# Statistics of the norms in two batches, and a first feed-forward layer with unrolled stages and pre-scaled, split weights

**Profile.** The page is one execution under the profiler, slowest core; times in us unless marked ns, Lnnn a source line. Parts: engine busy times, 40 slices in busy tenths (PEclk is TensorE's granted clock), DMA queues, the critical chain, the costliest instruction groups (busy, mean ns, idle before and its releaser), DMA issues.

```text
span 2123.5 us, 24133 instructions
## 1 busy us (share of the span) xinstructions
PE 1821.0 (86%) x7976; PEld 1239.4 (58%) x7976; DVE 1233.4 (58%) x2086; ACT 604.7 (28%) x1822; POOL 379.1 (18%) x300
## 2 busy tenths in 40 slices
PE   5999766999999998898599898998989984699879
PEld 2555343676667666345477676776767763455434
DVE  5899865263635356574653635536355475656485
ACT  1455353231313132251221413214132131211121
POOL 0444132201020200000503213032030305000000
PEclk9899888899999999999699999999999996799989
DMA  5000010000000012100011111111111104000000
GB/s 190 0 0 0 9 68 0 1 23 15 22 15 22 15 60 80 55 0 1 13 40 37 52 53 46 40 36 50 56 46 40 36 13 135 26 0 0 0 11 30
DMA packets 21795, 71.01 MB, mean 33 GB/s; under 512 B 3176, under 2 KB 4520, under 8 KB 18552
## 3 DMA queue, kind: packets, MB, share of 16 engines
q1 hardware_dynamic: 17112, 56.39, 7.5%
q0 software_dynamic: 4640, 14.09, 2.4%
HBM read 62.74 MB, written 7.73 MB: 33 GB/s over the span
## 4 chain that ended last, share of the span: by engine, by line
PE 63%; DVE 17%; issue 6%; DVEq 4%; ACT 3%; ACTq 3%; POOL 2%; DMA 1%; POOLq 1%; SPq 0%
PE bank L71 30%; PE bank L1911 7%; PE bank L893 4%; PE bank L1948 4%; PE bank L836 4%; PE bank L1189 3%; DVE slab L1084 2%; PE bank L871 2%; DVE small L424 2%; ACTq L956 2%; DVE small L1076 1%; PE bank L1391 1%; DVEq L431 1%; DVE slab L1107 1%; DVE slab L437 1%
## 5 line engine op out<-in xcount | busy, mean ns | idle before, releaser
L71 PE MATMUL bank<-x_part,x_part 128*128 128x512 f32 (+2 forms) x2176 | 619.8, 405 | 10.1 <-DVE X L1125 10.1
L71 PEld LDWEIGHTS bank<-x_part,x_part 128*128 128x128 f32 (+2 forms) x2176 | 401.7, 188 | 121.9 <-DVE X L1125 22.7
L986 POOL TENSOR_TENSOR x_part<-slab,x_part 128x2048 fp32r<-128x2048 f32 (+5 forms) x50 | 158.1, 3181 | 407.3 <-ACTq L923 406.6
L953 ACT ACTIVATE slab<-bank,small 128x128 f32<-128x128 f32 (+1 forms) x384 | 149.6, 402 | 187.1 <-DVE small L1076 185.9
L71 PE MATMUL bank<-x_part_-4096_65,x_part 128*128 128x512 f32 x512 | 165.3, 401 | 9.3 <-DVE slab L1055 7.6
L893 PE MATMUL bank<-slab 128*96 128x512 f32 (+1 forms) x256 | 129.7, 608 | 47.8 <-DVE slab L1107 47.8
L1911 PE MATMUL bank<-slab 128*128 128x512 f32 (+1 forms) x384 | 150.1, 548 | 0.7 <-ACT slab L1828 0.7
L836 PEld LDWEIGHTS bank<-slab 96*128 96x128 f32 (+1 forms) x1024 | 127.6, 193 | 25.4 <-issue 24.2
L1076 DVE TENSOR_REDUCE small<-bank 128x4 f32<-128x512 f32 (+1 forms) x96 | 83.1, 866 | 96.4 <-PE bank L836 96.4
L836 PE MATMUL bank<-slab 96*128 96x128 f32 (+1 forms) x1024 | 130.9, 276 | 0.0
L71 PE MATMUL bank<-x_part_-4096_49,x_part 128*96 128x512 f32 x384 | 124.6, 399 | 1.7 <-DVE x_part L1031 1.7
(11 more groups left out here) (258 smaller groups left out, 2798.2 us busy)
## 6 DMA issues: line engine op xcount, KB each, us to landing
slab<-in_wq SPq DMA_DIRECT2D x8, 1024.0 KB, 4.8
slab<-in_wo SPq DMA_DIRECT2D x8, 1024.0 KB, 4.8
slab<-in_ctxT SPq DMA_DIRECT2D x2, 2048.0 KB, 7.8
quantised_gate_up<-slab SPq DMA_DIRECT2D x16, 256.0 KB
slab<-in_wq SPq DMA_DIRECT2D x4, 768.0 KB, 4.3
slab<-in_wo SPq DMA_DIRECT2D x4, 768.0 KB, 5.5
X<-in_x SPq DMA_DIRECT2D x2, 1024.0 KB, 6.8
slab<-in_mask SPq DMA_DIRECT2D x1, 2048.0 KB, 10.6
```

What stands on the lines that cost most here:

```text
L71: mm = pe.matmul(to, l, r, start=first and i == 0, stop=last and i == 2)
L953: act.activation(Eb[b % 2][:, at:at + nk], bank[:, 2 * (b % 2) + at // 512, at % 512:at % 512 + nk], ACT.Exp, bias=nm[b % 2][:, h:h + 1], ...
L986: pool.tensor_tensor(low_[0:n], w[0:n], high[0:n].bitcast(F32), ALU.subtract)
```

**Starting point.**

| what | before |
|---|---|
| median of three runs | 2126.49 us (2123.53 to 2126.74) |
| profiled execution | 2125.33 us, span 2123.5 us |
| busy: PE, DVE, ACT, POOL | 1821.0, 1233.4, 604.7, 379.1 us |
| mean granted PE clock | 0.937 |
| 250 to 263 us: PE, DVE, ACT, POOL busy; clock | 7.64, 11.17, 1.44, 0.00; 0.50 |
| 263 to 287 us | 10.72, 8.12, 8.86, 8.71; 0.60 |
| 287 to 318 us | 24.95, 24.15, 20.44, 12.94; 0.94 |
| 318 to 366 us | 27.73, 27.70, 19.43, 10.58; 0.84 |

**Computes.**

```python
x_flat = x.reshape(-1, H).astype(jnp.bfloat16)          # H = 512, 1024 rows
qg, sg = _dynamic_quant(x_flat, inv_gate)               # round(x*inv/scale) in -127..127, scale per row
qu, su = _dynamic_quant(x_flat, inv_up)
gate_out = _quant_gemm(qg, sg, w_gate, s_wgate)         # (q @ w.T) * x_scale * w_scale[None, :], 256 columns
up_out = _quant_gemm(qu, su, w_up, s_wup)
inter = jax.nn.silu(gate_out) * up_out
inter = jnp.clip(inter, -10.0, 10.0).astype(jnp.bfloat16)
qi, si = _dynamic_quant(inter, inv_inter)
out = _quant_gemm(qi, si, w_down, s_wdown)
```

**Modification.** The aggregates, the addition of epsilon and the power are done for tiles 0 to 5 as soon as these are there, ahead of the barrier, and for tiles 6 and 7 in a second batch whose power lies behind it. In `f0` the loops are unrolled and the stages ordered anew; ACT does the norm, with a shift that DVE works out; the rounding's large constant is taken off while the transposed tile is copied from PSUM; POOL multiplies the weight scales into the weights during the first attention layer, and ACT and POOL split them into two fp32r parts, so each f32 product becomes two fp32r products; silu takes its scale itself; the down product is added to x in one operation. One small Silu ahead of the first tile loads ACT's table. The expert layers only get shared semaphores.

```diff
@@ -148,6 +148,11 @@
         wg0 = view(W0F, KC * I0).rearrange("p (k n) -> p k n", k=KC)
         wu0 = view(W0F + KC * I0, KC * I0).rearrange("p (k n) -> p k n", k=KC)
         wd0 = view(W0F + 2 * KC * I0, 2 * D).rearrange("p (k n) -> p k n", k=2)
+        NW0 = 2 * KC * I0 + 2 * D
+        f0_raw, f0_split = view(W0F, NW0), [parts12("f0_w", W1F + i * NW0, 1, NW0)[:, 0, :] for i in range(2)]
+        f0_wg, f0_wu = ([w[:, at:at + KC * I0].rearrange("p (k n) -> p k n", k=KC) for w in f0_split]
+                        for at in (0, KC * I0))
+        f0_wd = [w[:, 2 * KC * I0:NW0].rearrange("p (k n) -> p k n", k=2) for w in f0_split]
...
@@ -165,30 +172,45 @@
             e.drain().then_inc(s_bar, 1)
             e.wait_ge(s_bar, 4 * layer_no[who])
 
-        norm_no = {"DVE": 0, "POOL": 0}
+        EARLY = 6
+        norm_no = {"DVE": 0}
+
+        def dve_variances(dve, first, last):
+
+            dve.drain()
+            for b in range(first, last):
+                dve.bn_aggr(mv[:, b, :], st[:, b, :])
+            dve.drain()
+            dve.tensor_scalar(veps[:, first:last], mv[:, first:last, 1], EPS, None, ALU.add).then_inc(s_var, 1)
 
         def dve_moments(dve, b):
 
             dve.drain()
             dve.bn_stats(st[:, ds(b, 1), :].rearrange("p a n -> p (a n)"), Xb(b))
+            if isinstance(b, int) and b == EARLY - 1:
+                dve_variances(dve, 0, EARLY)
+            if isinstance(b, int) and b == B - 1:
+                dve_variances(dve, EARLY, B)
 
         def dve_stats(dve, scale=None):
 
             norm_no["DVE"] += 1
-            dve.drain()
-            for b in range(B):
-                dve.bn_aggr(mv[:, b, :], st[:, b, :])
-            dve.drain()
-            dve.tensor_scalar(veps[:, :], mv[:, :, 1], EPS, None, ALU.add).then_inc(s_var, 1)
-            dve.wait_ge(s_rstd, norm_no["DVE"])
+            dve.wait_ge(s_rstd, 2 * norm_no["DVE"] - 1)
             if scale is not None:
-                dve.tensor_scalar(rstd2[:, :], rstd[:, :], scale, None, ALU.mult)
-                dve.drain()
-
-        def pool_rstd(pool):
-            norm_no["POOL"] += 1
-            pool.wait_ge(s_var, norm_no["POOL"])
-            pool.tensor_tensor(rstd[:, :], veps[:, :], nhalf[:, :], ALU.pow).then_inc(s_rstd, 1)
+                dve.tensor_scalar(rstd2[:, 0:EARLY], rstd[:, 0:EARLY], scale, None, ALU.mult)
+                dve.drain()
+
+        def dve_stats_rest(dve, scale=None):
+
+            dve.wait_ge(s_rstd, 2 * norm_no["DVE"])
+            if scale is not None:
+                dve.tensor_scalar(rstd2[:, EARLY:B], rstd[:, EARLY:B], scale, None, ALU.mult)
+                dve.drain()
+
+        def pool_rstd(pool, layer, part):
+            first, last = ((0, EARLY), (EARLY, B))[part]
+            pool.wait_ge(s_var, 2 * layer + part + 1)
+            pool.tensor_tensor(rstd[:, first:last], veps[:, first:last], nhalf[:, first:last], ALU.pow).then_inc(s_rstd, 1)
 
         def norm(dve, dst, b, r=None):
             r = rstd if r is None else r
...
@@ -323,8 +345,6 @@
             pairs(pe, 2, B, lambda b, u: Y(b, u, False))
 
         def pool_x0(pool):
-            pool_rstd(pool)
-
             def values(n, u, first):
                 if not first:
                     pool.wait_ge(s0_O, n - 1)
@@ -340,6 +360,11 @@
                                    cols[0:65, C_BD:C_BD + H0].unsqueeze(2).to_broadcast([65, H0, P]),
                                    ALU.mult)
                 pool.drain().then_inc(s0_kbd, 1)
+            pool.wait_ge(s_w0f, 48)
+            pool.wait_ge(s_rows, 16)
+            for w, n, k, width in ((wg0, "swg", KC, I0), (wu0, "swu", KC, I0), (wd0, "swd", 2, D)):
+                pool.tensor_tensor(w, w, row(n).unsqueeze(1).to_broadcast([P, k, width]), ALU.mult)
+            pool.drain().then_inc(sf_scaled, 1)
             pool.wait_ge(s0_qk_out, B)
             pool.wait_ge(s0_v_out, B)
             pool.wait_ge(s0_qkv, B)
...
@@ -355,6 +380,8 @@
             pairs(pool, 2, PATCH - 2, steady)
             steady(PATCH - 2, 0)
             values(PATCH - 1, 1, False)
+            pool.wait_ge(sf_high, 1)
+            pool.tensor_tensor(f0_split[1], f0_raw, f0_split[0].bitcast(F32), ALU.subtract).then_inc(sf_split, 1)
 
         def act_x0(act):
 
...
@@ -364,6 +391,8 @@
             pairs(act, 0, B, v_out)
             act.wait_ge(s_rows, 16)
             act.activation(tcol[:, :], row("g"), ACT.Tanh).then_inc(s_set, 1)
+            act.wait_ge(sf_scaled, 1)
+            act.activation(f0_split[0], f0_raw, ACT.Copy).then_inc(sf_high, 1)
 
             def exps(n, u):
                 for c in range(2):
...
@@ -413,6 +444,7 @@
                 dve.drain().then_inc(s0_qk_out, 1)
             norm(dve, x0_xn[0], 0).then_inc(s0_xn, 1)
             first_pass(0, 0, 1)
+            dve_stats_rest(dve)
             pairs(dve, 1, B - 1, lambda b, u: first_pass(b, u, b + 1))
             first_pass(B - 1, 1, None)
             dve.wait_ge(s_set, 2)
...
@@ -470,200 +502,226 @@
                 dve.scalar_tensor_tensor(out=Xb(b), in0=x0_y[u], scalar=tg(0), in1=Xb(b),
                                          op0=ALU.mult, op1=ALU.add).then_inc(s0_X, 1)
                 dve_moments(dve, b)
-            pairs(dve, 0, B, add)
+            pairs(dve, 0, EARLY - 2, add)
+            for b in range(EARLY - 2, B):
+                add(b, b % 2)
 
 
 
 
         o = SCR
         f0_xb = [view(take(D // 2), D // 2, BF16) for _ in range(2)]
-        f0_xs = [view(take(2 * D), 2 * D).rearrange("p (s n) -> p s n", s=2) for _ in range(2)]
-        f0_q = [view(take(2 * D), 2 * D).rearrange("p (s n) -> p s n", s=2) for _ in range(2)]
-        f0_qT = [view(take(2 * D), 2 * D).rearrange("p (s n) -> p s n", s=2) for _ in range(2)]
...
-        sf_gu, sf_gs, sf_si, sf_ib, sf_xi, sf_rsi = (sem("f0_gateup"), sem("f0_gs"), sem("f0_silu"), sem("f0_inter"),
+        sf_gu, sf_si, sf_ib, sf_xi, sf_rsi = (sem("f0_gateup"), sem("f0_silu"), sem("f0_inter"),
                                                      sem("f0_xi"), sem("f0_rscale_i"))
         sf_qi, sf_Ti, sf_qiT, sf_Y = sem("f0_qi"), sem("f0_Ti"), sem("f0_qiT"), sem("f0_Y")
-
-
+        sf_Yread, n_Yread = s0_X, B
 
         def dve_f0(dve):
             dve_stats(dve)
-
-            def normed(b, u):
-                norm(dve, f0_xb[u], b).then_inc(sf_xb, 1)
-
-            def scales(b, u):
+            for first, last in ((0, EARLY), (EARLY, B)):
+                if first:
+                    dve_stats_rest(dve)
+                dve.scalar_tensor_tensor(out=f0_shift[:, first:last], in0=mv[:, first:last, 0], scalar=-1.0,
+                                         in1=rstd[:, first:last], op0=ALU.mult, op1=ALU.mult).then_inc(sf_shift, 1)
+
+            def scales(b):
                 dve.wait_ge(sf_xs, b + 1)
-                dve.tensor_reduce(f0_am[u], f0_xs[u], AX.X, ALU.max, apply_absolute_value=True)
-                dve.drain()
-                dve.tensor_scalar(f0_sc[u], f0_am[u], 1.0 / QMAX, 1e-8, ALU.mult, ALU.max)
-                dve.drain()
-                dve.reciprocal(f0_rs[u], f0_sc[u]).then_inc(sf_rs, 1)
-
-            def steady(b, u, first=False, ahead=3):
-
-                dve.wait_ge(sf_gu, b + 1)
-                dve.scalar_tensor_tensor(out=f0_gs[u], in0=bank[:, 2 + u, 0:I0], scalar=f0_sc[u][:, 0:1],
-                                         in1=row("swg"), op0=ALU.mult, op1=ALU.mult).then_inc(sf_gs, 1)
-                dve.scalar_tensor_tensor(out=f0_us[u], in0=bank[:, 2 + u, I0:2 * I0], scalar=f0_sc[u][:, 1:2],
-                                         in1=row("swu"), op0=ALU.mult, op1=ALU.mult)
-                dve.drain()
-                if ahead >= 2:
-                    scales(b + 2, u)
+                dve.tensor_reduce(f0_am[b], f0_xs[b % 3], AX.X, ALU.max, apply_absolute_value=True)
+                dve.drain()
+                dve.tensor_scalar(f0_sc[b], f0_am[b], 1.0 / QMAX, 1e-8, ALU.mult, ALU.max)
+                dve.drain()
+                dve.reciprocal(f0_rs[b], f0_sc[b]).then_inc(sf_rs, 1)
+
+            def gated(b):
+                u = b % 2
                 dve.wait_ge(sf_si, b + 1)
-                dve.tensor_tensor(f0_us[u], f0_us[u], f0_si[u], ALU.mult)
+                dve.scalar_tensor_tensor(out=f0_us[u], in0=bank[:, 2 + u, I0:2 * I0], scalar=f0_sc[b][:, 1:2],
+                                         in1=f0_si[u], op0=ALU.mult, op1=ALU.mult)
                 dve.drain()
                 dve.tensor_scalar(f0_ib[u], f0_us[u], 10.0, -10.0, ALU.min, ALU.max).then_inc(sf_ib, 1)
-                if ahead >= 3:
-                    normed(b + 3, 1 - u)
-                if not first:
-                    tail(b - 1, 1 - u)
+
+            def scale_i(b):
                 dve.wait_ge(sf_xi, b + 1)
-                dve.tensor_reduce(f0_ami[u], f0_xi[u], AX.X, ALU.max, apply_absolute_value=True)
-                dve.drain()
```

(271 more changed lines are left out.)

64 lines of the change are left out of this document (33 added, 31 removed).

**After the run.** Change in run time: -0.94%.

The changed kernel takes 2105.85 us (median of four runs, 2104.75 to 2109.88) against 2126.61 us; the ratio is 0.9906 (95% interval 0.9886 to 0.9925). It is faster by 20.8 us, where 36 us were forecast. The time lies at the upper end of the forecast range (2106), and by the ratio a little beyond it (0.9906 x 2126.5 = 2106.5).

A forecast was written before the change was run, and what follows sets the result against it. Prediction: waiting chains, not a full engine, set the pace at layer hand-overs and in the first feed-forward layer before the change; 2126.5 - 13 (hand-overs) - 23 (that layer) = 2090 us, 8 times in 10 between 2078 and 2106.

The forecast's parts named there:

- The hand-overs: Between layers: rstd of six tiles ready before the barrier saves some 2.1 us at each of six, 0.9 before the last: 13 us.
- The weight preparation: Preparing the first feed-forward layer's weights hides in the first layer, at whose end POOL idles for 29.8 us.
- The tile of the first feed-forward layer, 6.3 us: Mid-layer, a tile falls from 9.5 us to an estimated 6.3; PE takes some 6.2 us, DVE about 5.5.
- The start of that layer: First feed-forward layer: 22 us stay ahead of the first silu, within 75 us for the layer.
- its end: First feed-forward layer: 9 us for the last tile, after 7 x 6.3 = 44 us.
- the layer before: First feed-forward layer before the change: 98 us from the first aggregate; 75 instead of 98 saves 23 us.
- The sizes on PE: First feed-forward layer's fp32r products: four for down cost 0.9 us, sixteen of 256 columns between 1.9 and 3.7, say 2.5.
- The rival, PE at half clock through the whole layer: First feed-forward layer: thinner PE work, tile 11.5 us, layer 118 us, only hand-overs gain: 2134 us; slower given 0.02.

**Why the prediction was right in its direction and overstated the gain by 15 us.**

The kernel became 20.8 us faster, and 36 us had been forecast. By the two traces it gained 13.8 us in the seven hand-overs between layers and 14.4 us inside the first feed-forward layer, and it lost 6.9 us at the end of the first attention layer and 0.7 us elsewhere. The forecast had 13, 23 and 0. The shortfall by the traces, 15.3 us, is 6.9 us at the end of the attention layer, 8.6 us in the feed-forward layer and 0.7 us elsewhere, less 0.8 us that the hand-overs gave beyond 13.

**The hand-overs: right in each gap, but not all of it stays.** It was said that rstd for six tiles would be there before the barrier and that each hand-over would give 2.1 us, the last one 0.9, together 13 us (these terms add up to 13.5). The distance from the last statistics to the next norm fell by 2.1 us at five of them (from 3.6 to 1.5 us at four, from 3.8 to 1.7 at one), by 1.9 us at the first, where ACT does the norm (3.6 to 1.7), and by 1.4 us at the last (4.0 to 2.6). With the statistics alone put back into one batch the kernel took 2116.6 us, 10.8 us more than with two. That is about the five gaps of 2.1 us: the last layer is 1.7 us longer with two batches and so keeps nothing of its 1.4 us, and the first feed-forward layer ends equally late behind the attention layer with one batch and with two (80.9 and 81.0 us).

**The weight preparation "hides in the first layer, at whose end POOL idles for 29.8 us": this step failed, and cost about 7 us.** POOL was idle, and the subtraction did fit into its idle time (6.67 us of it). But it was not the engine's idle time that counted. DVE's multiplication of two SBUF tensors took 5.53 us instead of 0.69 and ended half a microsecond after POOL; PE waited 5.0 us for it and resumed at half clock. With the subtraction left out the kernel took 2098.0 us, 7.9 us less, and the multiplication 0.69 us; the layer ended 6.2 us sooner. With the subtraction moved behind the last attention patch, an addition of two SBUF tensors took 4.39 us instead of 0.75, while one that reads one of its tensors from PSUM kept its 0.75 us beside POOL. The Trainium skill has this on "SBUF — State Buffer", in the section "SBUF: two separate sides": a DVE instruction with two SBUF inputs and a GpSimd instruction that reads SBUF need the same pair of ports, whoever starts first holds it for the whole instruction, and the other one waits. The traces agree, with both long instructions ending 0.5 to 0.6 us after POOL's end. So does the trace of the kernel before, where this could have been read ahead of the change: 30 of 64 of the same multiplications started beside a POOL product of 1.89 us, took 1.87 to 2.00 us instead of 0.69, and ended 0.54 to 0.56 us behind it. The price is then what is left of POOL's instruction when DVE's comes, and a single one over 128x3072 leaves much.

**The tile of the first feed-forward layer, 6.3 us: this step failed; the tiles took 8.6 us more than forecast.** The forecast had read rightly that before the change a chain set the pace, and not a full engine. For the kernel after, it then added up the work of PE (6.2 us) and of DVE (5.5 us) and took the larger sum. It did not follow the new chain, which runs through POOL: DVE's program asks for the row maxima of tile b + 3, whose input POOL makes last, ahead of the maxima of tile b's intermediate, whose input had been ready for 4 us and which rounding, copy and next silu are waiting for. A tile took 8.47 us in the middle of the layer; DVE waited 15.5 us for that input in five tiles. From the first to the last silu it took 52.6 us, where 7 x 6.3 = 44 had been forecast; that is 7.5 us a tile, since the last tiles have no maxima for a later tile to wait for. With these stages of DVE in another order and nothing else changed the kernel took 2090.2 us, and a tile 5.86 us. So the sums were no bad estimate of what the engines allow (6.3 us against 5.86), and what they missed was the order of one engine's program.

**The start of that layer: 5 us better than said; its end: right within 1 us; the layer before: 4 us too long.** From the first norm to the first silu it took 17.1 us (21.5 before), and 22 had been put down. The last tile took 9.6 us, 9 were forecast. The layer took 79.3 us against a forecast 75. The 98 us that the forecast set against its 75 run from the first aggregate to the next layer's first aggregate, and by its own rows that is 97.3 us (262.50 to 359.81). From the first norm to the last statistics the layer before took 93.7 us. If the 22 us are meant from the first norm, as the 21.5 before suggest, then some 4 us of the 23 were never there to be saved, and 2.1 us of the hand-over stood in both terms of the sum.

**The sizes on PE: near, and with their preparation worth nothing measurable here.** Sixteen fp32r products of 256 columns took 2.1 us at full clock (2.5 said), four of 512 columns 1.09 (0.9 said). With f32 products put back, and the splitting of the weights gone with them, the kernel took 2104.9 us, no different from 2105.85: the fp32r products gave about 8 us in their layer, because f32 ones, partly at half clock (5.4 us for gate and up), do reach into the chain, and their preparation took 6.5 us away in the layer before. This holds for DVE's order as changed here. With the better order, at 5.86 us a tile, f32 products were not run; their work on PE, some 7 us a tile by an estimate from these rows (3.7, 1.9 and 1.5 us), would stand above it.

**The rival, PE at half clock through the whole layer with 2134 us,** did not come. From 287 to 349 us the granted clock was 0.85 of full speed, against 0.91 in the corresponding stretch before (287 to 359 us): lower, but with 37.8 us of busy time in those 62 us PE was not what a tile waited for.

The measured gain has two main causes: seven hand-overs shortened by 1.4 to 2.1 us (10.8 us of the kernel's time when the two batches alone are taken back), and a first feed-forward layer of 79.3 instead of 93.7 us. What took the rest of the forecast away is the order of DVE's stages in that layer (15.7 us come back when it alone is changed) and POOL's subtraction beside DVE's multiplications (7.9 us come back when it alone is left out). The two together exceed the shortfall of 15 us, because the layer's start went better than forecast and the new order brings a tile below the forecast 6.3 us. They were not run together. Which of the changes inside the feed-forward layer (no table loads, ACT's norm, fewer passes on DVE) brought how much of its 14.4 us was not taken apart either.

**What to carry to other kernels.**

Where a chain sets the pace, adding up each engine's work says only what could be reached: write the new chain down through every engine, and look in each in-order program for a stage that waits for late input while one with early input stands behind it. Before putting work into an engine's idle time, look at what its neighbour does at that moment: a long POOL operation beside DVE operations with two SBUF inputs is paid by DVE. Place it beside other work; moved by one stage it still cost 3.6 us, because it met the next such operation. Cutting it up was not tried here. A preparation that makes another layer faster has to be charged with what it delays where it runs.

**What the runs showed of the hardware.**

- A DVE operation over 128x512 with two SBUF inputs that starts beside a POOL operation reading and writing SBUF ended 0.54 to 0.56 us behind POOL's end: 5.53 us instead of 0.69, 4.39 instead of 0.75, and 30 times 1.87 to 2.00 instead of 0.69 in the kernel before. With one input in PSUM and one in SBUF it was untouched (0.75 us). A norm with one SBUF tensor as input (and a scalar per row) was held as well, 2.71 us instead of 0.55 beside POOL's scaling of the weights (27.85 to 30.56 us, POOL until 30.27).
- PE came back at half clock from a wait of 5.0 us, having run at full clock before it (granted clock 1.00 from 200 to 233 us): four transposes 1.12 us, against 0.60 to 0.66 us.
- Two fp32r products in place of one f32 product of the same columns: at full clock 2.1 us for sixteen against 3.6 to 3.7 us for eight with 256 columns, 1.09 us for four against 1.9 to 2.0 us for two with 512. (The profile counts each f32 product twice, as x16 and x4.)
